# A state-space scan by token blocks, with its operands replicated in DRAM, one square in some steps on VectorE, and the decay tanh spread over ScalarE

### Which function is being tuned?

```python
# B, L, D, N = 16, 112, 256, 16
def _L0_attn_ref(x, Wdt, bdt, WB, WC, A_log, Dp):
    dt = soft_clamp(softplus(x @ Wdt.T + bdt), 0.001, 0.1, 0.5)
    B_param = x @ WB.T
    C_param = x @ WC.T
    A = -jnp.exp(soft_clamp(A_log, -5.0, 5.0, 0.5))
    dA = jnp.exp(soft_clamp(dt[..., None] * A[None, None], -8.0, 8.0, 0.5))
    dB = dt[..., None] * B_param[:, :, None, :]
    def step(h, inp):
        dAt, dBt, xt, Ct = inp
        h = dAt * h + dBt * xt[..., None]
        h_norm = jnp.sqrt(jnp.sum(h * h, axis=(1, 2), keepdims=True))
        h = h * jnp.minimum(20.0 / (h_norm + 1e-08), 1.0)
        y = jnp.einsum('bdn,bn->bd', h, Ct) + Dp * xt
        return (h, y)
    ...
x = _layernorm(x + _L0_attn_ref(...))   # the scan, over 112 steps
x = _layernorm(x + _L0_xattn_ref(x, ctx_1024, ...))   # self attention, cross attention, feed-forward
x = _layernorm(x + _L0_ffn_ref(x, ...))   # a gated cell along the batch, then a tanh
```

### Which lines change?

x comes in ordered by blocks of 16 tokens. Only block 0 is taken to the end of the setup before the scan, the others get v, its pieces and their turned dt inside it. B goes into a zeroed image in DRAM as 8 replicated pieces on a diagonal and is loaded back as the wide operand, two blocks ahead; v's pieces are stored replicated, too. The decay argument of blocks 1 to 6 is formed by scale and bias of ACT's tanh, in 32 passes of 256 elements per block, one to three in a step. In steps 9, 10 and 15 of each block the square of chain 1 is on DVE. The order on DVE, PE and POOL within a step is new, and the loops are unrolled.

```diff
+DVE_SQUARES = (9, 10, 15)
+TANH_COUNT = (1, 2, 2, 2, 1, 2, 2, 2, 1, 3, 3, 2, 2, 2, 2, 3)
+V_STEPS = (2, 3, 4, 5, 6, 7, 8, 11)
...
+        b_image = nc.dram_tensor("b_image", (2, COMBOS, B * TB * B * N), BF16, kind="Internal").ap()
+        v_scratch = nc.dram_tensor("v_pieces", (BLOCKS, COMBOS, CH, P, D), BF16, kind="Internal").ap()
...
+        def tanh_of(T):
+            m, i = divmod(T + TB + 2, TB)
+            order = TANH_COUNT[TB - 2:] + TANH_COUNT[:TB - 2]
+            first = sum(order[:i])
+            return [(m, first + j) for j in range(order[i])] if 1 <= m < BLOCKS else []
...
+            def zero_image(i):
+                sp.dma_start(b_image[i].rearrange("j n -> (j n)").rearrange("(p n) -> p n", p=P), v_rows[:, 0, :])\
+                    .then_inc(b_zeroed[i], 16)
+            def store_b(k, q):
+                sp.wait_ge(b_zeroed[k % 2], 16)
+                if k > 1:
+                    sp.wait_ge(b_loaded[k - 2], 16)
+                sp.wait_ge(b_split, 3 if k else q + 1)
+                if k:
+                    sp.wait_ge(b_split, 3 + q + 1)
                 for c in range(CH):
+                    diagonal = b_image[k % 2, q:COMBOS:3].rearrange("j (m n) -> m j n", n=CH * P)[c * P:(c + 1) * P, :, 0:N]
+                    sp.dma_start(diagonal, b_pc[:, q, CH * k + c, :].unsqueeze(1).broadcast_to([P, diagonal.shape[1], N]))\
+                        .then_inc(b_stored[k], 16)
+            def load_b(k):
+                sp.wait_ge(b_stored[k], 6 * 16)
+                rows = bass.AP(b_image.tensor, (k % 2) * IMAGE, [[ROW - N, B], [IMAGE // COMBOS, COMBOS], [1, ROW]])
+                sp.dma_start(b_wide[:, k % 2, :], rows).then_inc(b_loaded[k], 16)
+            def store_v(k, q, c):
+                sp.wait_ge(v_split[q], CH * k + c + 1)
+                count = V_PIECES[q]
+                sp.dma_start(v_scratch[k, 3 * q:3 * q + count, c].rearrange("j p d -> p j d"),
+                             v_all[:, k % 2, q, c].unsqueeze(1).broadcast_to([P, count, D])).then_inc(v_stored[k], 16)
+            def load_v(k):
+                sp.wait_ge(v_stored[k], 6 * 16)
+                sp.dma_start(v_rows[:, k % 2, :], v_scratch[k].rearrange("j c (b t) d -> (c b) j (t d)", b=CB))\
+                    .then_inc(v_loaded[k], 16)
...
+            sp.wait_ge(zeroed, 1)
+            zero_image(0)
+            sp.dma_start(a_exp[:, :, :], a["L0_attn_A_log"].rearrange("(h p) n -> p h n", p=P)).then_inc(param_in[0], 16)
+            sp.dma_start(const[:, :], a["consts"]).then_inc(const_in, 16)
             load_x_rows(0)
-            load_next_v(0)
-            with nc.sync.Fori(1, BLOCKS - 1) as k:
-                load_x_rows(k)
-                load_next_v(k)
-                store_x1_rows(k - 1)
-            load_x_rows(BLOCKS - 1)
-            sp.wait_ge(v_loaded, 16 * len(V_PIECES) * BLOCKS)
-            load_v(0, 1, L)
-            store_x1_rows(BLOCKS - 2)
-            store_x1_rows(BLOCKS - 1)
+            for q in range(3):
+                store_b(0, q)
+            sp.dma_start(dp1[:, :], a["L0_attn_Dp"].unsqueeze(0).broadcast_to([P, D])).then_inc(param_in[1], 16)
+            store_c(0)
+            store_c(1)
+            zero_image(1)
+            load_b(0)
+            load_c(0, 0, 2)
+            for q in range(3):
+                for c in range(CH):
+                    store_v(0, q, c)
+            for i in range(2):
+                sp.wait_ge(b_zeroed[i], 16)
+            load_v(0)
+            load_x_rows(1)
+            for q in range(3):
+                store_b(1, q)
+            load_b(1)
+            for q in range(3):
+                for c in range(CH):
+                    store_v(1, q, c)
+            load_v(1)
...
+            for k in range(BLOCKS):
+                if k + 2 < BLOCKS:
+                    for q in range(3):
+                        store_b(k + 2, q)
+                if k:
+                    store_x1(k - 1)
+                if k + 2 < BLOCKS:
+                    for c in range(CH):
+                        for q in range(3):
+                            store_v(k + 2, q, c)
+                    for c in range(CH):
+                        sp.wait_ge(input_done[c], (k + 1) * TB)
+                    load_v(k + 2)
+                    load_b(k + 2)
+            store_x1(BLOCKS - 1)
...
-            def half_of_decay_arguments(T, slot, c):
-                g.wait_ge(decay_turned[c], T + 1)
-                dt_col = dt_cols[:, 0, bass.ds(c * (CB * L) + T, CB, step=L)]
-                g.tensor_tensor(ring[:, slot, 0, c, :].rearrange("p (b n) -> p b n", n=N),
-                                dt_col.unsqueeze(2).broadcast_to([P, CB, N]),
-                                a_exp[:, 0, :].unsqueeze(1).broadcast_to([P, CB, N]),
-                                ALU.mult).then_inc(z_low, 1)
...
+            def split_v(k, i):
+                c, part = divmod(i, 4)
+                n = CH * k + c + 1
+                rest, (hi, mid, lo) = v_rest[:, k % 2, c], [v[:, k % 2, c] for v in v_pc]
+                if part == 0:
+                    if c == 0:
+                        g.wait_ge(v_stored[k - 2], 6 * 16)
+                    g.wait_ge(v_made, n)
+                    g.tensor_copy(hi, rest).then_inc(v_split[0], 1)
...
+            for T in range(L):
+                k, s = step_of(T)
+                inverse_norm(T, 0)
+                inverse_norm(T, 1)
+                if s == 0 and k:
+                    for c in range(CH):
+                        spread_scales(k - 1, c)
+                if s == 1 and k:
+                    for c in range(CH):
+                        spread_c(k, 1, c)
+                if s in V_STEPS and k + 2 < BLOCKS:
+                    split_v(k + 2, V_STEPS.index(s))
+                if s == 9 and k:
+                    inverse_deviation(k - 1)
+                if s == 10 and k + 1 < BLOCKS:
+                    if k == 1:
+                        g.wait_ge(c_loaded[1], 32)
+                    for c in range(CH):
+                        spread_c(k + 1, 0, c)
+                if s in (14, 15):
+                    if k == 2:
+                        g.wait_ge(x_rows_in[1], 16)
+                    skip_rows(k, s - 14)
...
+            def decay_tanh(m, i):
+                hf, n = divmod(i, N)
+                if i == 0:
+                    act.wait_ge(dt_cols_done, CH * (m + 1))
+                    if m > 1:
+                        for c in range(CH):
+                            act.wait_ge(decay_turned[c], (m - 1) * TB - 1)
+                act.activation(z_of[m % 2][:, hf, n], dt_cols[:, m % 2, hf].rearrange("p c (b t) -> p (c b) t", t=TB),
+                               ACT.Tanh, bias=a_bias[:, hf, n:n + 1], scale=a_scale[:, hf, n:n + 1]).then_inc(tanh_done, 1)
...
-            def decay_tanh(T, slot):
-                act.wait_ge(z_low, (T + 1) * CH)
-                act.wait_ge(z_high, T + 1)
-                act.activation(ring[:, slot], ring[:, slot], ACT.Tanh, scale=-0.5 / (8.0 + 1e-8)).then_inc(tanh_done, 1)
...
+            for T in range(L):
+                k, s = step_of(T)
+                square(T, 0)
+                if s == 0 and k:
+                    take_outputs(k - 1)
+                for m, i in tanh_of(T)[0::2]:
+                    decay_tanh(m, i)
+                if s not in DVE_SQUARES:
+                    square(T, 1)
+                for m, i in tanh_of(T)[1::2]:
+                    decay_tanh(m, i)
+                if T + 3 < L:
+                    decay_exp(T + 3)
...
+            for T in range(L):
+                k, s = step_of(T)
+                norm_product(T, 0)
+                if T + 1 < L:
+                    input_product(T + 1, 0)
+                if T:
+                    output_product(T - 1, 1)
+                norm_product(T, 1)
+                if T + 1 < L:
+                    input_product(T + 1, 1)
+                for c in range(CH):
+                    if T + 2 < L:
+                        pe.wait_ge(decayed_done[c], T + 2)
+                        if s == 2 and k:
+                            row_scale_product(k - 1, c)
+                        turn_decay(T + 2, c)
+                output_product(T, 0)
+                if s in (0, 1) and k + 2 < BLOCKS:
+                    pe.wait_ge(dt_tanh, 2 if k == 0 else 3)
+                    pe.wait_ge(clamped_done[0], T + 1)
+                    pe.wait_ge(dt_cols_done, CH * (k + 2) + s)
+                    turn_rows(k + 2, s, norm_ps[0][:, D:2 * D])
...
+            def arguments(i, hf):
+                t0, t1 = Z_STEPS[i]
+                dve.tensor_tensor(ring[:, 0, t0:t1, hf].rearrange("p t c (b n) -> p t (c b) n", n=N),
+                                  dt_cols[:, 0, hf].rearrange("p c (b t) -> p t (c b)", t=TB)[:, t0:t1]
+                                  .unsqueeze(3).broadcast_to([P, t1 - t0, B, N]),
```

(251 more changed lines are left out.)

756 lines of the change are left out of this document (292 added, 464 removed).

### What did one profiled run look like?

The page is one execution under the profiler, slowest core; times in us unless marked ns, Lnnn a source line. Parts: engine busy times, 40 slices in busy tenths (PEclk is TensorE's granted clock), DMA queues, the critical chain, the costliest instruction groups (busy, mean ns, idle before and its releaser), DMA issues. The chain is left out here.

```text
span 712.8 us, 12865 instructions
## 1 busy us (share of the span) xinstructions
PE 599.5 (84%) x3498; PEld 458.1 (64%) x3498; DVE 484.1 (68%) x1587; ACT 375.9 (53%) x1077; POOL 342.4 (48%) x646
## 2 busy tenths in 40 slices
PE   3834889999999999999935699999999999999740
PEld 2433556666565666666523589898989898988630
DVE  2799998889898888988843364646464646463446
ACT  0576777787877877787721224242425152424133
POOL 0027878888888888888830222222222222222125
PEclk9955999999999999999975899999999999999965
DMA  7157020030300303010019614030303030300003
GB/s 249 11 154 173 26 49 2 1 89 0 88 0 15 74 0 88 0 33 0 7 42 245 239 35 113 26 112 26 112 26 112 26 112 26 112 13 26 14 13 103
DMA packets 42524, 46.16 MB, mean 65 GB/s; under 512 B 8472, under 2 KB 40200, under 8 KB 41368
## 3 DMA queue, kind: packets, MB, share of 16 engines
q1 hardware_dynamic: 42504, 45.93, 23.3%
HBM read 35.54 MB, written 6.71 MB: 59 GB/s over the span
## 5 line engine op out<-in xcount | busy, mean ns | idle before, releaser
L309 POOL TENSOR_TENSOR scale<-clamped,minus_half 128x1 f32<-128x1 f32 x224 | 138.9, 620 | 53.4 <-DVE clamped L704 52.4
L1017 POOL TENSOR_TENSOR ln_rstd<-ln_var,minus_half_b 112x1 f32<-112x1 f32 x64 | 41.0, 648 | 231.2 <-DVE ln_var L1401 231.2
L545 PE MATMUL y_ps<-x_cols,turned_c 128*128 128x256 f32 x448 | 136.1, 386 | 0.5 <-POOL turned_c L324 0.2
L690 DVE SCALAR_TENSOR_TENSOR x_cols<-decayed,scale,input_ps 128x256 f32<-128x256 f32 x224 | 107.6, 480 | 33.6 <-POOL scale L309 21.2
L448 ACT ACTIVATE x_cols<-x_cols 128x256 f32<-128x256 f32 x224 | 93.3, 416 | 67.1 <-DVE x_cols L690 66.9
L536 PEld LDWEIGHTS norm_ps<-sumsq,const 128*128 128x128 f32 x448 | 67.3, 189 | 81.7 <-ACT x_cols L448 81.4
L301 POOL TENSOR_TENSOR ring<-dt_cols,a_exp 128x128 f32<-128x128 f32 x240 | 102.9, 432 | 5.2 <-ACT dt_cols L424 5.2
L536 PE MATMUL norm_ps<-sumsq,const 128*128 128x1 f32 x448 | 85.8, 261 | 20.3 <-ACT x_cols L448 8.8
L524 PE MATMUL decay_ps<-const,ring 128*128 128x128 f32 x452 | 96.1, 295 | 0.0
L698 DVE TENSOR_TENSOR decayed<-x_cols,decay_ps 128x256 f32<-128x256 f32 x224 | 93.2, 416 | 0.1
L530 PE MATMUL input_ps<-v_rows,b_wide 128*128 (+1 forms) x226 | 62.2, 275 | 11.7 <-DVE b_wide L679 11.7
(11 more groups left out here) (148 smaller groups left out, 1016.0 us busy)
## 6 DMA issues: line engine op xcount, KB each, us to landing
ctx_cols<-in_ctxT SPq DMA_DIRECT2D x16, 375.0 KB
ctx_rows<-in_ctx SPq DMA_DIRECT2D x16, 375.0 KB
v_rows<-v_pieces SPq DMA_DIRECT2D x12, 384.0 KB, 5.2
all_rows<-fresh SPq DMA_DIRECT2D x16, 224.0 KB, 4.4
w<-in_L_xattn_w SPq DMA_DIRECT2D x2, 1024.0 KB, 12.5
gate_w<-in_gateT SPq DMA_DIRECT2D x1, 2048.0 KB, 18.3
x_cols<-in_xT SPq DMA_DIRECT2D x2, 896.0 KB, 9.1
turned_c<-in_x SPq DMA_DIRECT2D x1, 1792.0 KB, 14.5
```

Of the source, the lines that this page charges most:

```text
L309: g.tensor_tensor(scale[c][:, s:s + 1], clamped[c][:, :], minus_half[:, :], ALU.pow)\
L545: pe.matmul(y_ps[c][:, 0:D], turned_set[c][:, s * P:(s + 1) * P], h[c][s % 2], start=(s == 0), stop=(s == TB - 1)).then_inc(y_step[c], 1)
L690: dve.scalar_tensor_tensor(out=h[c][s % 2], in0=decayed[c][:, :], scalar=scale[c][:, (s - 1) % TB:(s - 1) % TB + 1], in1=input_ps[c][:, 0: ...
```

### How long did it take before?

| what | value |
|---|---|
| median of 3 runs | 718.26 us (716.57 to 718.58) |
| the profiled execution's own time | 714.57 us |
| its span | 712.8 us |
| PE busy | 599.5 us (84%) |
| DVE busy | 484.1 us (68%) |
| ACT busy | 375.9 us (53%) |
| POOL busy | 342.4 us (48%) |

### What did the forecast say?

The prediction took the recurrence, not one engine's throughput, to bound the kernel where the change acts. From 718 us it took 22 for the scan's steps and 16 for the earlier start: 680 us, 8 in 10 between 662 and 698.

### Did it help?

New time over old: 0.9779, so faster.

The changed kernel takes 701.73 us (median of 4 runs, 701.47 to 702.71) against 717.92 us (median of 4, 716.57 to 718.58). The ratio is 0.9779, 95% interval 0.9761 to 0.9797: 16.2 us faster. 680 us had been forecast, with a range of 662 to 698.

What follows compares the result with a forecast made beforehand.

Steps and rivals of the forecast that it cites:

- 22 us of gain: In the scan: 2.47 us per step, 0.20 less than 2.67, times 111 steps, saves 22 us.
- The bound of the kernel before: Where the change acts, the recurrence through DVE, ACT, PE, DVE and POOL, 2.67 us a step, binds, not one engine's throughput.
- the size of the tanh pass: On ACT in the scan: each 256-element tanh was priced at 0.42 us, as a square of 256 elements.
- close under the new period: ACT's work per scan step, two squares, two tanh and an exponential, about 2.3 us, fits just within the new step.
- rival: In the scan, ACT's tanh and POOL's splits stretch steps to 2.85 us, start saves nothing: 738 us; chance of slower 0.04.
- The first state at about 48 us: Setup before the scan: the first state comes at about 48 us instead of 63.8, saving 16 us.
- The loop at 2.3 us: Chain 0's recurrence in the scan takes about 2.3 us without the clamp's 0.26 us wait behind chain 1's state on DVE.
- 2.47 us a step all in: Length forecast for each of the scan's 111 steps, 0.20 us less than the 2.67 before.
- extra work on VectorE is felt directly: In the scan, added DVE work lengthens the step, since the second clamp stands ahead of the next state; no size given.
- The second half is untouched: The kernel's second half was taken as unchanged, with no term in the sum.

### Why was the prediction wrong?

The main cause of the measured outcome: the changed kernel is 16.2 us faster because its scan starts 17.2 us earlier (46.6 us against 63.8), and the scan itself, for which 22 us of gain had been forecast, takes as long as before (296.6 us against 296.5), because each of the 192 tanh passes with a per-partition scale and bias and a scattered write keeps ScalarE for 0.61 us. In a step with two of them ScalarE is full, at 2.57 us; in a step with one it holds chain 1's square back. With the pass made light in both ways, the scan took 283.6 us.

- **The bound of the kernel before, a recurrence from VectorE through ScalarE, TensorE, VectorE and GpSimd, and no single engine's throughput: right for ScalarE, open for VectorE.** ScalarE waited there 66.9 us for a new state before its squares. VectorE was busy 35.0 of 40 us, and only 77 of the 224 states show a wait for the power; steps took 2.53 us, but 2.70 where VectorE had statistics to take. How much of its 2.67 us a step was VectorE's own work was not tried.
- **The step that failed: the size of the tanh pass.** The forecast priced it at the 0.42 us of a square of 256 elements, and so ScalarE at 4 x 0.42 + 0.62 = 2.3 us a step, "close under the new period". The pass measured 0.61 to 0.63 us start to start, and ScalarE 2.57 us a step with no gap, over the 2.48 us of the recurrence. The other terms were a little high (0.40 us for a square and 0.53 for the exponential, start to start), so the two tanh alone carry the miss. The square had neither a scale tile nor a scattered write, so its row was no price for this pass. With the writes side by side a pass fell from 812 to 585 ns and the kernel to 689.2 us. With a constant scale and no bias tile, it fell to 637 ns and the kernel to 688.6 us. With both, it fell to 399 ns and the kernel to 687.3 us. The pass as it stands thus cost the kernel 12.5 to 14.5 us (11.5 to 13 by the ratios to the kernel before, timed beside each). The decay factors of these three runs are misplaced or wrong; they price the pass and are no kernels to use. Putting the three squares per block back on ScalarE made it 709.95 us, 8.2 us slower, which fits the same bound from the other side.
- **"Close under the new period", with only ScalarE's sum counted: a second way in which the pass costs, which the forecast had in its rival alone.** In a step with a single tanh ScalarE idles 0.54 us, and the step still takes 2.58 us: the tanh stands between the two squares, chain 1's square starts 0.16 us after its state is done, and chain 0's next state waits behind chain 1's clamp. With passes 0.50 us apart or closer these steps fell to 2.48 us, too. With chain 1's clamp moved behind chain 0's next state this wait is gone, and the steps with two tanh still averaged about 2.58 us, so ScalarE's sum bounds those by itself.
- **ScalarE's pass, term by term.** Of 812 ns, 399 are the pass itself, 585 - 399 = 186 the two per-partition operands, and 637 - 399 = 238 the scattered write, which together give 823. Start to start in a row of five it is the operands that weigh more: 0.31 us for the light pass, 0.49 with the operands and 0.43 with the scattered write. The Trainium skill, page "ScalarE: Activation LUTs", section "What ACT_TABLE_LOAD costs", states 186 ns + 0.833 ns per element with immediate operands and about 93 ns more for each per-partition pointer operand. An estimate from these figures is 399 ns for 256 elements and 186 ns for two such operands, and the runs agree with both. With one stride of 64 bytes throughout, a pass took 810 ns against 816 (medians) and the kernel 700.7 us, so 64 bytes between elements cost as much as 2 KB. The Trainium skill, page "SBUF — State Buffer", section "Door 1: The DMA port swizzle", says that accesses to the same 16-byte line run at full bandwidth and that each step to another line costs; the runs agree, as both strides leave the line with every element.
- **The first state at about 48 us: right.** It came at 46.6; no run tried apart what in the setup gave this. But that was not yet the start of the scan's rhythm. ScalarE still had 1.9 us of block 0's tanh and 3.1 us of block 1's ahead of the first square, so the second state came 7.1 us after the first. The forecast took every step alike; this costs about 4.6 us over a plain step. It stays even with both costs of the pass taken away: there the first two steps took 5.6 and 3.7 us, 4.3 over two plain ones, and the other 109 averaged 2.52 us against the 2.47 forecast, 5 us more. Together that is the 9.4 us by which the scan of 283.6 us still lies above 111 x 2.47 = 274.2.
- **The loop at 2.3 us without the wait behind chain 1's state, and 2.47 us a step all in: half right.** The loop with ScalarE free is 2.48 us, close to the 2.47. That extra work on VectorE is felt directly came true: in the last block the steps with a square on VectorE took 2.59 us. The 2.3 is not to be had by moving one clamp: with chain 1's clamp ahead of chain 0's state, chain 0 waits for it, and with it behind, chain 0's own clamp waits behind chain 1's state. Both orders showed 2.49 us in the block without tanh, and the second was 3.4 us slower as a whole.
- **"The second half is untouched": so in code, not in time.** The second part starts 15.8 us earlier (355.93 us against 371.73), not 17.1, and waits slightly more for its first inputs, so that 14.1 us are left from the second pair of batch rows on. The profiled execution of the changed kernel lost another 2.2 us behind the last pair, which that with side-by-side writes did not (45.7 us to the end against 43.7; 43.5 before). The two profiled executions thus differ by 11.9 us and the medians by 16.2, as the kernel before was profiled 3.4 us under its median and the changed one 1.0 over. What the waits behind the scan come from was not tried.
- **The rival, a slowdown by the same tanh passes and POOL's splits of v: half its mechanism is what happened.** The passes did fall between the links of the chain, but stretched the steps from 2.48 us to 2.63 on average and not to 2.85, and the earlier start held. POOL's splits did no harm: POOL waited 101 us for the clamp between 80 and 320 us, and no state waited for POOL there.

### What carries over to other kernels?

Price an instruction from a row with the same operands and the same access pattern, not only the same number of elements: a per-partition scale and bias and a strided write doubled this one. When work is moved onto an engine to clear a recurrence, add up that engine's step from start to start; once the sum passes the recurrence's own period, the engine becomes the clock, and shifting single instructions off it paid here (8.2 us for the squares). Look also at what the moved work stands in front of: one pass between two squares held the step at 2.58 us while the engine idled later in it. A block that runs without the moved work, as the last one here, shows within one trace what the rest would do.

### What did the runs show of the hardware?

- ACT, 256 f32 elements, tanh: 399 ns with constant scale and side-by-side writes, 585 with scale and bias tiles, 637 with a scattered write, 812 with both; the two costs add up to within 11 ns.
- Start to start, five passes in a row with both costs took 0.58 us each (3.14 us, the last one's 0.81 taken off, over four), with the operands alone 0.49 ((2.55 - 0.58) / 4), with the scattered write alone 0.43 ((2.33 - 0.62) / 4), and with neither 0.31 ((1.62 - 0.40) / 4). Passes with a scattered write thus overlap by about 0.2 us, the others by 0.1, and the length of such a pass overstates what it takes of ACT.
- A write stride of 64 bytes was as dear as one of 2 KB (810 against 816 ns, medians).
